# Four chained graph networks on one core: attention differences by identity matmuls on TensorE, and 15 picked edges in the second convolution

### What is the reference?

```python
w_m = (efeat @ W_msg + b_msg).reshape(E, 16, 16)
w_a = (efeat @ W_attn + b_attn).reshape(E, 16, 16)
e1 = w_m * feat[src][:, :, None]
e2 = w_a * feat[src][:, :, None]
seg_max = segment_max(e2, dst)
ex = exp(e2 - seg_max[dst])
ft = segment_sum(e1 * ex / segment_sum(ex, dst)[dst], dst).sum(axis=1)
```

### Which lines change?

In the attention the subtraction of `fall` goes away. TensorE forms the difference in PSUM, two columns at a time from the last column down, as ident @ vals + neg_ident @ peak, in banks 6 and 7; ScalarE reads it there with the exponential, in 7 instructions a chunk instead of one. The ring of score banks has 6 instead of 8. The scores' operands are 128 rows high instead of 17; the new rows are zero. The flags are copied two chunks ahead instead of three. The second convolution picks 15 columns in 5 groups instead of 12 in 4. In all stages the picked values lie with the far index innermost before they are masked and reduced.

```diff
...
 BLOCK = NEAR * P
-PICK = {"gcn1": (12, 2), "gcn2": (12, 4)}
+PICK = {"gcn1": (12, 2), "gcn2": (15, 5)}
 PICK.update({f"nnconv{i}": (8, 2) for i in range(DEPTH)})
...
     return k // 2
+def two(g):
+    return (J3 - 1, 1) if g == 0 else (J3 - 1 - 2 * g, 2)
+TWOS = (J3 + 1) // 2
...
         ident = sb("ident", [P, P])
+        neg_ident = sb("neg_ident", [P, P])
         last_edge = sb("last_edge", [NP, NT], I32)
...
         xrows = [carve(P, J3 * 16) for _ in range(R3)]
-        efTs = [carve(17, J3 * P) for _ in range(R3)]
-        Wcat = carve(17, 2, CC)
+        efTs = [carve(P, J3 * P) for _ in range(R3)]
+        Wcat = carve(P, 2, CC)
         flag_all = carve(P, 2, COLS)
...
         flags3_made = sem("flags3_made"); peaked = sem("peaked"); leveled = sem("leveled")
-        risen = sem("risen"); dropped = sem("dropped")
+        diff_made = sem("diff_made"); dropped = sem("dropped")
         risen_exp = sem("risen_exp"); decay_exp = sem("decay_exp")
...
             sp.dma_start(table16.rearrange("(p t) c -> p t c", t=NT), X[:, :, :]).then_inc(table_written, 16)
+            sp.wait_ge(ready3, 1)
             for half_, (w, b) in enumerate(((Wa, ba), (Wm, bm))):
...
-            sp.wait_ge(ready3, 1)
             src3 = src.rearrange("p (k u) -> p k u", u=J3)
...
                     sp.wait_ge(wa_ready, k * J3 - (R3 - 1) * J3)
-                sp.dma_start(efTs[s], ef3[:, k, :]).then_inc(ef_loaded[s], 16)
+                sp.dma_start(efTs[s][0:17, :], ef3[:, k, :]).then_inc(ef_loaded[s], 16)
                 if before:
...
-                act.wait_ge(risen, k + 1)
-                nc.scalar.activation(vals[s][:, :, 0:CC], vals[s][:, :, 0:CC], ACT.Exp).then_inc(risen_exp, 1)
+                for g in range(TWOS):
+                    u0, n = two(g)
+                    act.wait_ge(diff_made, k * TWOS + (g + 1))
+                    nc.scalar.activation(vals[s][:, u0:u0 + n, 0:CC],
+                                         ps[:, 6 + g % 2, 0:n * CC].rearrange("p (u c) -> p u c", u=n), ACT.Exp).then_inc(risen_exp, 1)
                 act.wait_ge(dropped, k + 1)
...
                 nc.scalar.activation(decay, drop, ACT.Exp).then_inc(decay_exp, 1)
-                if not known(k) or k + R3 < N3:
-                    flags3(k + R3, s)
+                if not known(k) or k + R3 - 1 < N3:
+                    flags3(k + R3 - 1, (s + R3 - 1) % R3)
             act.wait_ge(ready3, 1)
-            for k in range(R3):
+            for k in range(R3 - 1):
                 flags3(k, k)
...
             pe.wait_ge(tail_ready, 1)
-            RING = 8
-            def body3(k, s):
-                pe.wait_ge(ef_loaded[s], third_of(k) * 16 + 16)
-                for u in range(J3):
-                    back_ = RING if u >= RING else (J3 - RING if u < J3 - RING else J3)
+            RING = 6
+            def scores3(k, s, us):
+                for u in us:
+                    back_ = RING if u >= RING else (1 if u == 0 else J3 - RING)
                     if not known(k) or k * J3 + u - back_ >= 0:
...
+            def diffs3(k, s):
+                for g in range(TWOS):
+                    u0, n = two(g)
+                    if g == 0:
+                        pe.wait_ge(peaked, k * J3 + J3)
+                    else:
+                        pe.wait_ge(leveled, k * (J3 - 1) + 2 * g)
+                    if not known(k) or k * TWOS + g >= 2:
+                        pe.wait_ge(risen_exp, k * TWOS + max(g - 1, 0))
+                    to = ps[:, 6 + g % 2, 0:n * CC].rearrange("p (u c) -> p u c", u=n)
+                    nc.tensor.matmul(to, ident[:, :], vals[s][:, u0:u0 + n, 0:CC], start=True, stop=False)
+                    nc.tensor.matmul(to, neg_ident[:, :], peak[s][:, u0:u0 + n, :], start=False, stop=True).then_inc(diff_made, 1)
+            def body3(k, s):
+                more = not known(k) or k + 1 < N3
+                s1 = (s + 1) % R3
+                if more:
+                    pe.wait_ge(ef_loaded[s1], third_of(k + 1) * 16 + 16 if s1 or known(k) else third_of(k) * 16 + 32)
+                    scores3(k + 1, s1, range(RING))
+                diffs3(k, s)
+                if more:
+                    scores3(k + 1, s1, range(RING, J3))
+            pe.wait_ge(ef_loaded[0], 16)
+            scores3(0, 0, range(J3))
             over_chunks3(pe, body3)
...
             step(v.tensor_copy(want, want_i))
+            step(v.tensor_scalar(neg_ident[:, :], ident[:, :], -1.0, None, ALU.mult))
             dve.wait_ge(pre_pe, 1)
...
                                 dve.wait_ge(kept_rows, k * groups + (gb_ + g - 1))
-                            v.tensor_tensor(kept[g % 2][:, 0:per * FAR * CP].rearrange("p (u f c) -> p u f c", u=per, f=FAR),
-                                            ps[:, bank, 0:per * FAR * CP].rearrange("p (u f c) -> p u f c", u=per, f=FAR),
-                                            mask[:, k, c0:c0 + per, :].unsqueeze(3).broadcast_to([P, per, FAR, CP]),
+                            v.tensor_tensor(kept[g % 2][:, 0:per * FAR * CP].rearrange("p (u c f) -> p u c f", u=per, f=FAR),
+                                            ps[:, bank, 0:per * FAR * CP].rearrange("p (u c f) -> p u c f", u=per, f=FAR),
+                                            mask[:, k, c0:c0 + per, :].unsqueeze(2).broadcast_to([P, per, CP, FAR]),
                                             ALU.mult).then_inc(masked, 1)
...
                             v.tensor_reduce(r[:, c0 - first:c0 - first + per, :],
-                                            kept[(g - 1) % 2][:, 0:per * FAR * CP].rearrange("p (u f c) -> p u c f", u=per, f=FAR),
+                                            kept[(g - 1) % 2][:, 0:per * FAR * CP].rearrange("p (u c f) -> p u c f", u=per, f=FAR),
                                             AX_X, ALU.add).then_inc(kept_rows, 1)
...
                               for a in (table_f, table_r))
-                    tp = [a.rearrange("p a b -> p (a b)")[:, 0:FAR * NEAR * CP].rearrange("p (n f c) -> p n f c", n=NEAR, c=CP)
+                    tp = [a.rearrange("p a b -> p (a b)")[:, 0:FAR * NEAR * CP].rearrange("p (n c f) -> p n f c", n=NEAR, c=CP)
                           for a in table_p]
...
+            for s in range(R3):
+                step(v.memset(efTs[s], 0.0))
+            step(v.memset(Wcat, 0.0))
             step(v.memset(vals[R3 - 1][:, J3 - 1, :], 0.0))
...
                 v.tensor_tensor(vals[s][:, u, :].rearrange("p (a i o) -> p a i o", a=2, i=16),
-                                ps[:, u % 8, :].rearrange("p (a i o) -> p a i o", a=2, i=16),
+                                ps[:, u % 6, :].rearrange("p (a i o) -> p a i o", a=2, i=16),
                                 xrows[s][:, u * 16:(u + 1) * 16].unsqueeze(1).unsqueeze(3).broadcast_to([P, 2, 16, 16]),
...
                 dve.wait_ge(leveled, k * UP + UP)
-                v.tensor_tensor(vals[s][:, :, 0:CC], vals[s][:, :, 0:CC], peak[s], ALU.subtract).then_inc(risen, 1)
                 if not known(k) or k >= 1:
...
-                dve.wait_ge(risen_exp, k + 1)
+                dve.wait_ge(risen_exp, k * TWOS + TWOS)
                 v.tensor_tensor(vals[s][:, :, CC:2 * CC], vals[s][:, :, CC:2 * CC], vals[s][:, :, 0:CC], ALU.mult)\
```

### What did one profiled run look like?

The page is one execution under the profiler, slowest core; times in us unless marked ns, Lnnn a source line. Parts: engine busy times, 40 slices in busy tenths (PEclk is TensorE's granted clock), DMA queues, the critical chain, the costliest instruction groups (busy, mean ns, idle before and its releaser), DMA issues.

```text
span 8847.7 us, 141173 instructions
## 1 busy us (share of the span) xinstructions
PE 6472.9 (73%) x49882; PEld 4409.0 (50%) x49882; DVE 6934.5 (78%) x10342; ACT 2118.3 (24%) x2706; POOL 6031.0 (68%) x5496
## 2 busy tenths in 40 slices
PE   0599677699979979997999578567756666666661
PEld 0366577566656656665666477556732222222220
DVE  5644466499969979996999366355559999999998
ACT  0266000244344425443444100100000010010010
POOL 1477577677667757775776477577777777777771
PEclk9999788799989989998999666677755555555555
DMA  3254222233323323332333122121114344344342
GB/s 125 80 160 150 46 53 55 55 97 105 85 78 96 105 67 95 96 105 67 96 96 94 43 53 51 36 35 30 30 56 155 145 158 155 145 158 155 145 160 102
DMA packets 377963, 844.92 MB, mean 95 GB/s; under 512 B 186171, under 2 KB 293407, under 8 KB 340692
## 3 DMA queue, kind: packets, MB, share of 16 engines
q1 hardware_dynamic: 199569, 722.95, 22.6%
q0 software_dynamic: 173776, 67.08, 6.7%
q10 hardware_dynamic: 4464, 52.82, 1.4%
HBM read 386.02 MB, written 456.18 MB: 95 GB/s over the span
## 4 chain that ended last, share of the span: by engine, by line
issue 36%; DVE 32%; POOL 24%; DMA 4%; PE 2%; DVEq 1%; SPq 0%; ACT 0%; POOLq 0%
POOL arena L666 21%; DVE arena L1508 7%; DVE arena L1666 4%; DVE arena L1695 4%; DVE arena L1501 3%; POOL arena L679 3%; DVE arena L1710 2%; DVE arena L1686 2%; DVE arena L1543 1%; DVE arena L1409 1%; DVE arena L1416 1%; DMA arena<-dst_rows,arena 1%; DVE arena L1655 1%; DMA arena<-table,index 1%; PE ps L988 1%
## 5 line engine op out<-in xcount | busy, mean ns | idle before, releaser
L666 POOL DMA_INDIRECT arena<-table,index x3100 | 3039.3, 980 | 1220.5 <-issue 871.8
L949 PE MATMUL ps<-arena 128*128 128x80 bf16 (+1 forms) x35805 | 2033.8, 220 | 373.1 <-DVE arena L1409 148.5
L949 PEld LDWEIGHTS ps<-arena 128*128 128x128 bf16 x35805 | 1934.1, 105 | 575.0 <-issue 245.2
L1134 PE MATMUL ps<-arena 17*128 17x512 f32 x1612 | 1398.4, 1061 | 792.4 <-DVE arena L1655 744.3
L988 PE MATMUL ps<-kW3s,arena 128*128 128x256 f32 x6448 | 1835.0, 407 | 0.0
L698 POOL DMA_INDIRECT arena<-table,index x806 | 1571.6, 1950 | 288.5 <-issue 245.4
L1508 DVE TENSOR_REDUCE arena<-arena 128x32 f32<-128x512 f32 x1612 | 1610.3, 1005 | 0.0
L1134 PEld LDWEIGHTS ps<-arena 17*128 17x128 f32 x1612 | 523.2, 329 | 1666.2 <-DVE arena L1655 966.6
L666 POOL DMA_INDIRECT arena<-rel,index x961 | 1027.6, 1069 | 448.4 <-issue 278.4
L988 PEld LDWEIGHTS ps<-kW3s,arena 128*128 128x128 f32 x6448 | 1098.6, 190 | 452.9 <-issue 367.6
L1501 DVE TENSOR_TENSOR arena<-ps,arena 128x512 f32<-128x512 f32 x1612 | 1078.6, 676 | 40.5 <-DMA arena<-table,index 36.3
(11 more groups left out here) (289 smaller groups left out, 5415.0 us busy)
## 6 DMA issues: line engine op xcount, KB each, us to landing
arena<-h_dram SPq DMA_DIRECT2D x124, 1664.0 KB
sum_rows<-arena SPq DMA_DIRECT2D x62, 3328.0 KB, 10.1
peak_rows<-arena SPq DMA_DIRECT2D x62, 1664.0 KB, 16.7
arena<-table,index POOLq DMA_INDIRECT x3906, 3.4
h_dram<-arena ACTq DMA_DIRECT2D x31, 1664.0 KB
sums<-arena SPq DMA_DIRECT2D x186, 208.0 KB
arena<-pick_index SPq DMA_DIRECT2D x93, 384.0 KB
arena<-pick_index SPq DMA_DIRECT2D x124, 256.0 KB
```

The lines of the kernel that those rows point to most:

```text
L666: nc.gpsimd.indirect_dma_start(r[:, u * C:(u + 1) * C], None, tables[st], bass.IndirectOffsetOnAxis(index[:, s, u:u + 1], 0))\
L949: mm = nc.tensor.matmul(to, hot[s][:, near, c * P:(c + 1) * P], part[:, near, :], start=(near == 0 and q == 0), stop=(near == NEAR - 1 and ...
L1134: nc.tensor.matmul(ps[:, u % RING, :], efTs[s][:, u * P:(u + 1) * P], Wcat.rearrange("p a b -> p (a b)"), start=True, stop=True).then_inc( ...
```

### How fast was the old version?

| | |
|---|---|
| time, median of 3 | 8849.57 us |
| the profiled execution | 8849.51 us, its span 8847.7 us |
| mean granted TensorE clock | 0.775 |
| TensorE matmul busy | 6472.9 us, 73% |
| VectorE busy | 6934.5 us, 78% |
| GpSimd busy | 6031.0 us, 68% |
| ScalarE busy | 2118.3 us, 24% |

### What was expected?

VectorE was taken to set the attention's pace, before and after, provided TensorE's clock rose. From 8850 us, less 225, 45 and 80, plus 20 for set-up and waits, came 8520 us; range 8435 to 8690 us.

### Did it help?

Run time went down by 4.3%.

The kernel now takes 8470.84 us (median of 4 runs, 8466.91 to 8472.77); the kernel before took 8851.01 us beside it (8845.25 to 8852.98). The ratio is 0.957, 95% interval 0.9556 to 0.9584: 380 us less. The profiled execution has a span of 8471.0 us, and the mean granted clock of TensorE rose from 0.775 to 0.884.

What follows compares the result with a forecast made beforehand.

Steps and rivals of the forecast that it cites:

- Three gains: 225 us from the attention's subtraction, 45 us from contiguous reductions in the message stages, 80 us in the second convolution.
- a reserve of 20 us: New set-up and ragged waits were to give back some 20 us of the gains.
- 225 us: Attention: taking the subtraction off VectorE removes 62 instructions of 3.63 us, while VectorE goes on setting the pace.
- The doubt: Attention: TensorE's clock stays at 0.50, 45 us a chunk, 680 us more, about 9430 us; chance of slower 0.14.
- a comparison of stages: Clock 1.00 in the message stage with 128-row operands, 0.85 in the second convolution, 0.50 in the attention; expected to rise.
- 45 us were forecast: Message stages: contiguous reductions of picks save 205 ns x 248 = 51 us on VectorE, 99% busy, so 45 us less.
- The term that was mis-sized: Second convolution: 11 gathers instead of 14, GpSimd needs 15.8 us, TensorE's picks bound near 17 us; 80 us less.

### Why was the prediction right?

The forecast was 8520 us; 8470.84 us were measured, inside 8435 to 8690 us. Three gains were named and all three were real. The sum was 50 us too high, and its errors partly cancelled: the second convolution gave 36 us more than forecast, the first relational one 16 us that weren't in the sum, and a reserve of 20 us was mostly not needed, while the attention gave 21 us less.

The main cause of the 380 us is the subtraction that left VectorE in the attention. VectorE is busy 99% of the time there, before and after, so its time is the stage's. Without that instruction of 3.63 us the attention took 2123.4 us instead of 2327.0, 204 us less. With the subtraction put back on VectorE the kernel took 8673.1 us, 202 us more; with everything left as changed and one VectorE instruction of the same shape added, 8669.1 us, 198 us more.

The forecast had 225 us, the busy time of the 62 instructions; 21 us of it didn't arrive. Successive instructions overlap a little: before, the next one started 3.54 us after the subtraction (7326.66 to 7330.20 us in the trace), which makes 5 us in 62 chunks. The period fell by only 3.37 us a chunk. The other 0.17 us, 10 us in all, lie at the small instruction that followed the subtraction and now follows the backward maximum directly: at its distance to the next score product (start and duration in us; the first two rows before, the last two after):

```profile
7330.20 0.48 DVE L1704 SCALAR_TENSOR_TENSOR arena<-arena 128x256 f32<-128x256 f32 x1
7330.60 0.68 DVE L1655 TENSOR_TENSOR arena<-ps,arena 128x512 f32<-128x512 f32 x1
```

```profile
7053.01 0.49 DVE L1743 SCALAR_TENSOR_TENSOR arena<-arena 128x256 f32<-128x256 f32 x1
7053.87 1.29 DVE L1695 TENSOR_TENSOR arena<-ps,arena 128x512 f32<-128x512 f32 x2 [0.37 <-issue]
```

From start to start that is 0.40 us in every chunk before. After, inside the loop, it is 0.44 us in two chunks of three and 0.86 us in the third, the one in which VectorE's sequencer (the part of the engine that feeds it instructions) jumps back to the start of the loop. Before, the records of this jump lie within the 3.6 us of the subtraction; now nothing covers them. With an instruction of the same shape put in the subtraction's place the distance was 0.40 us again. The last 5 us are one wait for TensorE, in front of the second chunk's scores (5.1 us).

The doubt was TensorE's clock, and it was judged rightly, by a comparison of stages: the clock rose, and TensorE didn't set the pace. Had it stayed at 0.50, 52 passes of 0.87 us would have needed 45 us a chunk and the kernel would have been slower. It rose to 0.91, not quite the 1.00 of the forecast, and TensorE was busy 26 us a chunk instead of 22 (415 of 500 us, at 31.38 us a chunk). It stays off the path even so: with a quarter of its passes taken away the period was 31.37 us against 31.38. The height of the operands had a large part in the clock. With the scores 17 rows high it was 0.70 and the kernel took 8542.5 us, 72 us more. So the zero rows are worth 72 us beside the differences, and nothing without them: with 128-row scores and the subtraction on VectorE the attention took 2327.4 us. The stages that the forecast compared differ in busy time as well as in height; that height does it by itself came out only in these runs.

The message steps lost 44.7 us, where 45 us were forecast from a contiguous reduction of 384 elements in 542 ns. 320 elements took 466 ns, forecast 475. VectorE's busy time in these reductions fell by 53 us, forecast 51; that 45 of them would arrive had no working, and it fitted. With the old layout back these steps took 46 us more. The layout brought 14 us more in the first relational convolution and 11 us in the second graph convolution, which the forecast left out. The Trainium skill, "SBUF — State Buffer", section "Door 1: The DMA port swizzle", says that SBUF has lines of 16 bytes and that an access pattern pays for each new line. The rows here fit: with the far index at a stride of 64 or 128 bytes 480 elements took 968 ns, contiguous 643 ns. No run tells this cause from another price of a stride.

The term that was mis-sized is the second convolution: 80 us forecast, 115.7 us measured, and 109 us lost again when 12 picks were put back. The forecast had TensorE bound the chunk near 17 us, and its rows don't give that figure: 920 passes in 74.78 us are 81 ns a pass, so 225 passes would need 18.3 us and the gain would be 43 us. That the 80 us weren't further off is luck. TensorE does bound the chunk (200 us busy of 200), but at 15.5 us: its 225 passes take 69.1 ns each (200 us / 2895 passes), at a clock of 1.00, where the 81 ns were measured at 0.85 and with pauses. The period of this stage's scan, first to last start over 30 chunks, went from 19.41 to 15.47 us. What VectorE waited for shows the change of sides: from 1000 to 1450 us it was 112.4 us for the gathers before, and now it is none for them and 36.1 us for TensorE. With 12 picks GpSimd's 14 gathers set 19.32 us, and TensorE waited. GpSimd isn't far behind with 11 gathers, forecast at 15.8 us: it waits for no other engine in this stretch either, so its own time is close to 15.5 us too.

The 20 us set aside for set-up were too many: the second relational convolution with the attention's set-up grew by 7.1 us, and between the last gather of relation rows and the attention's first gather there are 6.2 us more (65.1 us before, 71.3 us after), where four new clearing instructions stand (three of 1.45 us and one of 0.48 us, 6.0 us from the first start to the start of what follows).

### What carries over to other kernels?

Find the engine that is busy 99% of a stage, and take whole instructions off it, even at a poor price elsewhere: here 3.4 us of VectorE were bought with about 11 us of TensorE a chunk (26 passes of 0.43 us). Ask first what the buying engine's clock will be, and read it from stages whose operands are as high as the new ones. When the load of a stage will change its clock, count its passes and price each at the clock that it will run at, rather than scaling a busy share. A long instruction also covers what its engine's sequencer does behind it: when it goes, the jump of a loop can come to light.

### What did the runs show of the hardware?

The granted clock followed the height of the operands more than the busy time. 26 passes 17 rows high, back to back for 22.55 us, stayed at 0.87 us each, the 1.2 GHz level. The same scores 128 rows high, with zeros in the 111 new rows, went from 0.85 to 0.43 us a pass within 6 us, and the clock over 500 us was 0.70 at 41% busy, against 0.50 at 64%. With low scores behind high differences the clock fell in the middle of a run of 14 low passes without a pause (0.43 us apart, then 0.85). The Trainium skill, "TensorE: Matmul & The Clock Gate", section "What's actually happening", says that the gate goes by how busy the array has been; the runs agree with its two levels, but busy time alone doesn't give the clock here: TensorE had 0.50 at 64% busy with 17-row passes and 0.70 at 41% with 128-row ones.
